# Layer 1 of a two-layer decoder: gate and up projections with features on partitions, four tiles at a time, a third pair of banks for the shared scores, and a reordered first pass

**Profiler page.** The page is one execution under the profiler, slowest core; times in us unless marked ns, Lnnn a source line. Parts: engine busy times, 40 slices in busy tenths (PEclk is TensorE's granted clock), DMA queues, the critical chain, the costliest instruction groups (busy, mean ns, idle before and its releaser), DMA issues.

```text
span 1722.7 us, 25511 instructions
## 1 busy us (share of the span) xinstructions
PE 1429.0 (83%) x9752; PEld 924.4 (54%) x9752; DVE 1120.9 (65%) x2569; ACT 686.2 (40%) x1274; POOL 121.4 (7%) x98
## 2 busy tenths in 40 slices
PE   4899999999999999999989999768985666665665
PEld 1766765765765665675676576447772222222343
DVE  4468467566755755746846756657675777775676
ACT  1353343434434334335335334213444666663111
POOL 2002001001100100200200200030000000000010
PEclk9999999999999999999999999979995555556786
DMA  9100000000000000000000003030002666772000
GB/s 345 49 5 5 16 4 5 10 10 6 10 10 6 10 10 6 10 10 5 1 17 4 5 10 105 19 103 7 7 5 58 132 129 140 134 134 57 7 6 13
DMA packets 160216, 70.11 MB, mean 41 GB/s; under 512 B 137696, under 2 KB 155488, under 8 KB 159584
## 3 DMA queue, kind: packets, MB, share of 16 engines
q1 hardware_dynamic: 158944, 68.13, 15.6%
q10 hardware_dynamic: 1152, 0.36, 0.1%
HBM read 29.67 MB, written 5.24 MB: 20 GB/s over the span
## 4 chain that ended last, share of the span: by engine, by line
PE 65%; DVE 20%; issue 7%; ACT 5%; POOL 1%; DMA 1%; SPq 0%; DVEq 0%; POOLq 0%; ACTq 0%
PE ps_p L1467 13%; PE ps_t L1483 12%; PE ps_t L1489 6%; PE ps_s L1663 6%; DVE w_moe L1390 5%; PE ps_o L1681 4%; PE ps_o L1523 4%; PE ps_s L1505 3%; PE ps_p L1505 3%; PE ps_o L1663 3%; PE ps_o L1637 2%; PE ps_s L1823 2%; PE ps_s L1851 2%; PE ps_o L1823 1%; ACT bigT L737 1%
## 5 line engine op out<-in xcount | busy, mean ns | idle before, releaser
L1483 PE MATMUL ps_t<-ident,probs 128*128 128x128 f32 x1072 | 168.7, 281 | 24.4 <-ACT probs L851 11.7
L737 ACT ACTIVATE probsT<-ps_t 128x512 f32<-128x512 f32 x232 | 137.1, 595 | 129.3 <-PE ps_t L1483 128.9
L1483 PEld LDWEIGHTS ps_t<-ident,probs 128*128 128x128 f32 x1072 | 131.4, 144 | 69.5 <-ACT probs L851 16.9
L765 ACT ACTIVATE probs<-probs 128x512 f32<-128x512 f32 x192 | 120.2, 626 | 104.5 <-DVE probs L994 104.4
L737 ACT ACTIVATE bigT<-ps_t 128x512 f32<-128x512 f32 (+1 forms) x160 | 85.5, 564 | 136.0 <-PE ps_t L1483 132.9
L1467 PE MATMUL ps_p<-w_qkv,xinT 128*128 128x512 f32 (+1 forms) x240 | 107.7, 574 | 31.1 <-DVE row_max L939 18.7
L1663 PE MATMUL ps_s<-w_moe,xbT 128*128 128x352 f32 x352 | 121.7, 470 | 5.3 <-DVE probs L1215 5.3
L1489 PE MATMUL ps_t<-ident_b 128*128 128x512 bf16 x432 | 123.8, 402 | 0.0
L1823 PE MATMUL ps_o<-keys2T,w_moe 48*128 48x512 bf16 x128 | 66.0, 617 | 57.0 <-ACT w_moe L887 56.6
L1390 DVE TENSOR_REDUCE w_moe<-ps_o 128x1 f32<-128x1024 f32 x64 | 78.3, 1223 | 44.4 <-PE ps_o L1823 44.4
L887 ACT ACTIVATE w_moe<-ps_o,w_moe 128x1024 int16<-128x1024 f32 x64 | 77.0, 1203 | 61.8 <-DVE w_moe L1392 60.8
(11 more groups left out here) (301 smaller groups left out, 2705.6 us busy)
## 6 DMA issues: line engine op xcount, KB each, us to landing
w_moe<-in_wT_gu SPq DMA_DIRECT2D x1, 5632.0 KB, 18.9
w_moe<-in_wT_down SPq DMA_DIRECT2D x1, 2816.0 KB, 25.7
w_qkv<-in_wT_qkv SPq DMA_DIRECT2D x1, 2048.0 KB, 9.3
w_out<-in_wT_out SPq DMA_DIRECT2D x1, 2048.0 KB, 19.1
keys<-keys2T SPq DMA_DIRECT2D x8, 256.0 KB, 2.1
keys2T<-keys SPq DMA_DIRECT2D x1, 2048.0 KB, 13.1
w_moe<-w_moe SPq DMA_TRANSPOSE x128, 2.7
w_qkv<-in_wT_qkv SPq DMA_DIRECT2D x2, 512.0 KB, 8.2
```

The lines of the kernel that those rows point to most:

```text
L737: nc.scalar.activation(dst, src.bitcast(BF16) if dst.dtype == BF16 else src, ACT.Copy)\
L765: nc.scalar.activation(probs[:, g % 4, :], probs[:, g % 4, :], ACT.Exp, scale=scale)\
L1483: ins = nc.tensor.transpose(dst[:, i * P:(i + 1) * P], src(i), ident_b[:] if bf else ident[:])
```

**Starting point.**

- median of three runs: 1724.72 us
- the profiled execution / its span: 1724.53 us / 1722.7 us
- busy over the span: TensorE 1429.0 us, weight loads 924.4, VectorE 1120.9, ScalarE 686.2, GpSimd 121.4
- last experts and change of layer, about: 1088 to 1165 us
- first pass, about: 1165 to 1310 us, 17.3 us a step in the middle
- second pass, about: 1310 to 1569 us, 31.5 us for 16 heads
- third pass, about: 1569 to 1723 us, 17.1 us a tile in the middle
- second pass, one head: exponential on ScalarE 1.20 us and 0.19 us to read its sum; transposing DMA 1.23 us in the queue of SyncE, 2.7 us to landing (median)

**Task.**

```python
def _L1_xattn_ref(x, cond, Wq, bq, Wkv, bkv, Wp, bp):     # 16 heads of 16 features
    q = (x @ Wq + bq).reshape(1, B * N, H, hd)
    kv = (cond @ Wkv + bkv).reshape(1, -1, 2, H, hd)       # all 1024 rows are keys of all 1024 queries
    q = _fq_sym(q * scale, axis=-1); k = _fq_sym(k, axis=-1); v = _fq_sym(v, axis=2)
    attn = jax.nn.softmax(jnp.einsum('bhqd,bhkd->bhqk', q, k), axis=-1)
    attn = _fq_unsigned(attn, axis=-1)
    return jnp.einsum('bhqk,bhkd->bhqd', attn, v)...@ Wp + bp
def _L1_ffn_ref(x, gate_w, up_w, down_w, gate_scale, up_scale, down_scale):   # 256 -> 768 -> 256
    def _quantized_matmul(x, w, scale):
        return jnp.einsum('bsi,io->bso', x, w.astype(jnp.float8_e4m3fn).astype(x.dtype)) * scale
    gate = jax.nn.silu(_quantized_matmul(x, gate_w, gate_scale))
    up = _quantized_matmul(x, up_w, up_scale)
    return _quantized_matmul(gate * up, down_w, down_scale)
x = _layernorm(x + _L1_attn_ref(...))                      # causal, 16 heads of 16
x = _layernorm(x + _L1_xattn_ref(x, ctx_2048, ...))
x = _layernorm(x + _L1_ffn_ref(x, ...))
```

**Modification.**

- In the third pass gate and up have the features on the partitions: for a block of 128 features the weights are stationary, and four tiles (512 rows) stream. There are 12 such blocks, six for each four tiles. The scales are then one number per partition, folded into the tanh and into two operations of VectorE that read PSUM directly. The product comes out as the down projection needs it, so its transposes go. Two of the four operations of each split go to ScalarE. The first four tiles are projected, normed and split ahead of the first block; the last four, beside the blocks.
- In the second pass the scores rotate over three pairs of banks.
- In the first pass some turns and projections change places; gate, up and down weights are all rounded there, a piece in each of the steps 2 to 10; the memsets go elsewhere. The shared values are quantised on VectorE in step 1 instead of on GpSimd before the pass, and the scales are loaded as 12 numbers per partition and waited for only ahead of the third pass.

```diff
-PIECES = KD * I1 // PIECE
-LAST_DVE = {0: ("gate", 0), 1: ("gate", 1), 2: ("gate", 2), 3: ("up", 0), 4: ("up", 1), 6: ("up", 2)}
+PIECES = [(name, j) for name in ("gate", "up", "down") for j in range(KD * I1 // PIECE)]
+ROUND_FROM = 2
...
+        def shared_scores(u):
+            return (ps_s, ps_o, ps_t)[u % 3]
+        def block_banks(b):
+            return ps_s if b % 2 == 0 else ps_o
...
-            sp.dma_start(s_gate1, row("L1_ffn_gate_scale", I1)).then_inc(ld_w["scales1"], 16)
-            sp.dma_start(s_up1, row("L1_ffn_up_scale", I1)).then_inc(ld_w["scales1"], 16)
+            sp.dma_start(scales1[:, 0:2, :], a["ffn_scales"]).then_inc(ld_w["scales1"], 16)
...
-            pool.wait_ge(v_scaled, 1)
-            pool.wait_ge(ld_values, 16)
-            nc.gpsimd.tensor_tensor(values, values, v_recip.unsqueeze(1).broadcast_to([P, TILES, D]), ALU.mult)\
...
 # ScalarE, third pass
+            def gate(b):
+                act.wait_ge(gate_up1, b + 1)
+                if b >= 2:
+                    act.wait_ge(gated1, b - 1)
+                nc.scalar.activation(tts[:, b % 2, :], block_banks(b)[:, 0, :], ACT.Tanh,
+                                     scale=scales1[:, 2, b % IB:b % IB + 1]).then_inc(tanhed1, 1)
+            def fuse_parts(b):
+                act.wait_ge(fused, b + 1)
+                nc.scalar.activation(fusep[b][:, 0, :], fuse[:, b % 2, :], ACT.Copy).then_inc(ffirst, 1)
+                act.wait_ge(frest, b + 1)
+                nc.scalar.activation(fusep[b][:, 1, :], tmpf[:, b % 2, :], ACT.Copy).then_inc(fsecond, 1)
...
 # VectorE
-                    if not project and e in LAST_DVE and debug > 3:
-                        round_fp8(*LAST_DVE[e])
+                    if not project and e == E - 4 and debug > 3:
+                        for lane in lanes:
+                            step(nc.vector.memset(lane.stack, 0.0))
...
             dve.wait_ge(ld_w["l1"], 16 * 9)
-            dve.wait_ge(ld_w["scales1"], 16 * 2)
...
-                if i < PIECES:
-                    round_fp8("down", i)
+                if i == 1:
+                    dve.wait_ge(ld_values, 16)
+                    nc.vector.tensor_tensor(values, values, v_recip.unsqueeze(1).broadcast_to([P, TILES, D]), ALU.mult)\
+                        .then_inc(v_quantised, 1)
...
+                if ROUND_FROM <= i < ROUND_FROM + len(PIECES):
+                    round_fp8(*PIECES[i - ROUND_FROM])
...
+            def gate_up_block(b):
+                banks, j = block_banks(b), b % IB
+                dve.wait_ge(tanhed1, b + 1)
+                nc.vector.scalar_tensor_tensor(gs[:, b % 2, :], tts[:, b % 2, :], 1.0, banks[:, 0, :], ALU.add,
+                                               ALU.mult).then_inc(gated1, 1)
+                dve.wait_ge(gated1, b + 1)
+                nc.vector.scalar_tensor_tensor(fuse[:, b % 2, :], gs[:, b % 2, :], scales1[:, 3, j:j + 1],
+                                               banks[:, 1, :], ALU.mult, ALU.mult).then_inc(fused, 1)
...
+            for b in range(2 * IB):
+                n, x = beside(b)
+                d = b - IB - 2
+                gate_up_block(b)
                 if n is not None:
+                    in5(n)
+                if d >= 0:
+                    in6(d)
+                fuse_rest(b)
+                if n is not None:
+                    out5(n)
+                if d >= 0:
+                    out6(d)
+                fuse_last(b)
+                if x is not None:
+                    x5_rest(x)
+                    x5_last(x)
...
 # TensorE, second pass
-                    psum = ps_s if u % 2 == 0 else ps_o
+                    psum = shared_scores(u)
...
-                    if u >= 2:
-                        pe.wait_ge(exp2, u - 1)
+                    if u == 2:
+                        turned("qs", LAST)
+                    if u >= 3:
+                        pe.wait_ge(exp2, u - 2)
...
 # TensorE, third pass
+            def gate_and_up(b):
+                half, j = b // IB, b % IB
+                if j == 0:
+                    pe.wait_ge(parts5, HT * (half + 1))
+                if b >= 2:
+                    pe.wait_ge(fused, b - 1)
+                for i, w in ((0, w_gate1), (1, w_up1)):
                     for k in range(KD):
                         for part in range(3):
+                            ins = nc.tensor.matmul(block_banks(b)[:, i, :], w[:, k, j * P:(j + 1) * P],
+                                                   x5p[:, part, k, half * HALF:(half + 1) * HALF],
+                                                   start=(k + part == 0), stop=(k == KD - 1 and part == 2))
                 ins.then_inc(gate_up1, 1)
...
+            for b in range(2 * IB):
+                n, x = beside(b)
                 if n is not None:
+                    out_turn(n)
+                gate_and_up(b)
+                if n is not None:
+                    out_project(n)
+                if x is not None:
+                    x5_turn(x)
+                if IB < b <= IB + HT:
+                    down(b - IB - 1)
+            for d in (LAST - 1, LAST):
+                down_blocks(d, ps_t[:, d % 2, 0:D], range(IB - 1))
+            down(HT)
+            down(HT + 1)
+            for d in (LAST - 1, LAST):
+                down_blocks(d, ps_t[:, d % 2, 0:D], [IB - 1]).then_inc(last_down, 1)
```

More of the change, by code:

```diff
@@ L125, with beside @@
 TURN_LAG = 6
-STEPS_A, STEPS_C = TILES + 3, TILES + 2
+STEPS_A = TILES + 3
 def at_a(i):
     return [n if 0 <= n < TILES else None for n in (i, i - 1, i - 2, i - 3)]
-def at_c(i):
-    return [n if 0 <= n < TILES else None for n in (i, i - 1, i - 2)]
+HT = TILES // 2
+HALF = HT * P
+STARTED = [("oq", 0), ("oq", 1), ("oq", 2), ("x5", 0), ("oq", 3), ("x5", 1), ("x5", 2), ("x5", 3)]
+def beside(b):
+    return HT + b if b < HT else None, HT + b - 1 if 1 <= b <= HT else None
 def transposes1():
@@ L142, in transposes1 @@
         p, s, q, r = at_a(i)
[L143 to L148, removed]
+        keys += [("x3", p), ("o1", q), ("qs", r)]
+        keys += [("p", None if s is None else G1 * s + g) for g in (0, 1)] + [("x4", q), ("qk0", p)]
+        keys += [("p", None if s is None else G1 * s + g) for g in (2, 3)] + [("qk1", p)]
+    keys += STARTED
+    for j in range(IB):
+        n, x = beside(j)
+        keys += [("oq", n), ("x5", x)]
     return [(key, n) for key, n in keys if n is not None]
@@ L155, in projections1 @@
         p, s, q, r = at_a(i)
-        keys += [("out1", q), ("q1", p), ("k1", p), ("v1", p), ("q2", q)]
+        keys += [("q1", p), ("out1", q), ("k1", p), ("v1", p), ("q2", q)]
     keys += [("av", t) for t in range(TILES)]
-    for i in range(STEPS_C):
-        a, g, d = at_c(i)
-        keys += [("out2", a), ("down", d)]
+    keys += [("out2", t) for t in range(TILES)] + [("down", t) for t in range(HT + 2)]
     return [(key, n) for key, n in keys if n is not None]
@@ L313, in decoder @@
         over = Region(w_moe)
-        s_gate1, s_up1 = over.take(I1), over.take(I1)
+        scales1 = over.take(4, IB)
         e2 = over.take(2, TILES * P)
@@ L500, in decoder @@
                  v_wide=rest.take(nv1), att=att[:], attT=attT[:], x4T=xaT[:], q2=rest.take(D), stack=stack,
-                 max2=rest.take(2, H1), x5=xb[:], x5T=xbT[:], x5p=rest.take(3, KD, P, dt=BF16), fuse=rest.take(I1),
-                 fuseT=rest.take(IB, P), fusep=rest.take(3, IB, P, dt=BF16), x6=xc[:]),
-            Lane(sem, 1, xinT=outs.take(KD, P), qk_pad=pads(freed.take(2 * H1 * PAD)),
+                 max2=rest.take(2, H1), x6=xc[:]),
+            Lane(sem, 1, xinT=outs.take(KD, P), qk_pad=pads(v_all[:, 0:2 * H1 * PAD]),
                  qkT=bigT[:, 8:16, :], v_wide=rest.take(nv1), att=dups.take(D), attT=dups.take(KD, P),
                  x4T=outs.take(KD, P), q2=rest.take(D), stack=stack_of(keys.take(H1 * STK // 2)),
[L506 to L512, removed]
-        ffn_down = flat(ropes[:])
-        tmp5, tmpf = free.take(KD, P), free.take(FWB, P)
+                 max2=rest.take(2, H1), x6=free.take(D))]
+        ffn_down = flat(ropes[:])
+        x5p = freed.take(3, KD, TILES * P, dt=BF16)
+        homes = [Region(keys2T[:].rearrange("p a b c -> p (a b c)").bitcast(F32)), Region(turn_words),
+                 Region(flat(w_qkv1))]
+        fusep = [homes[b // 5].take(3, HALF, dt=BF16) for b in range(2 * IB)]
+        tmp5 = free.take(LANES, D)
+        tts, gs, fuse, tmpf = squares, ropes[:, 0:2, :], probs[:, 0:2, :], probs[:, 2:4, :]
         N4, N5, N6 = (Norms(sem, f"_{n}", *zip(*((r, rest.take(6), rest.take(2), rest.take(1)) for r in pair)))
@@ L518, in decoder @@
         assert nv1 >= (H1 - 1) * (HD1 + 1) + WIDE
-        for used in (rest, freed, outs, keys, dups, free):
+        for used in (rest, freed, outs, keys, dups, free, *homes):
             assert used.at <= used.ap.shape[-1]
@@ L709, in _ @@
                 power1(N4, t)
[L710 to L715, removed]
+            for N in (N5, N6):
```

(128 more changed lines are left out.)

200 lines of the change are left out of this document (70 added, 130 removed).

**Estimate beforehand.** The prediction took four stretches as bound differently: the second pass by waits for banks, the third by VectorE and its chain with TensorE. Savings of 49 + 36 + 10 + 8 + 2 = 105 us gave 1620 us, range 1588 to 1655.

**After the run.** Faster: a run takes 7.0% less time than it did.

The kernel takes 1604.01 us (median of four runs, 1601.04 to 1605.64) against 1724.86 us before: a ratio of 0.9296, 95% interval 0.9279 to 0.9312. The profiled executions span 1601.9 and 1722.7 us, 120.8 us apart.

The account below looks back on a forecast made before the run.

Parts of the forecast that it names:

- Second pass: Second pass: a third pair of score banks ends the wait for banks; 128 heads times 0.38 us give 49 us.
- The first half: Second pass: two heads cost 3.92 us in a wait for the same pair of banks; a third pair removes it.
- The second half: Second pass: without the bank wait VectorE's maxima are left as the limit, taken as 1.58 us a head.
- a slower transpose under a denser stream: Second pass, danger: the transposing DMA slows, so heads keep 1.97 us; part of the 1735 us case, slower 0.03.
- Third pass: Third pass: 48 transposes, evictions and VectorE work go; about 110 instead of 153 us, counted as 36 us.
- The tail: Third pass: the part after the twelve blocks, put at 18 us.
- with some waiting: Third pass: allowance for waiting, by which about 110 instead of 153 us was counted as only 36 us.
- The 10 us before the last norm: Third pass: 10 us in which GpSimd stands still, left in as unchanged.
- Last experts: Last experts: six pieces of 2.6 us leave VectorE, which sets their pace there; 8 us saved.
- First pass: First pass: bound by TensorE, it takes the rounding pieces in VectorE's idle time; 2 us saved.
- Change of layer: Change of layer: the 8.5 us scales wait goes, the 5 us rounding shrinks, VectorE gains the quantising; 10 us saved.
- The way to a slower kernel that was named: Second pass keeps 1.97 us a head, third gains nothing, first-pass rounding costs 10 us more: 1735 us; slower 0.03.

**Why the prediction was right, and where its terms were off.**

The change saves 121 us: third pass 48.6 us, second pass 43.7 us, the stretch from the last experts to the end of the first pass 29.6 us. The causes are these. In the second pass each head waited for one of two pairs of score banks, and a third pair ends that: alone, in the kernel before, it took 52.7 us off. In the third pass about 17 us come with less work on VectorE and 31 us with the schedule of four tiles at a time. In the last experts six roundings on VectorE had kept TensorE waiting, and its clock fell. The forecast of 1620 us (measured: 1604.0) named these stretches rightly. Its terms missed by -5.3, +12.6 and +9.6 us, and that the first offsets part of the others is luck.

**Second pass: 49 us were forecast, 43.7 came.** The reading was that each head waits for one of two pairs of score banks, and that a third pair leaves VectorE's maximum as the limit at 1.58 us a head. The first half is shown: with the third pair alone in the kernel before, first to last maximum fell from 250.3 to 199.6 us, and the whole kernel by 52.7 us. The second half failed. The forecast counted a transpose by the 1.23 us that it takes in the queue, and not by its 2.7 us to landing inside a loop. The new limit was not VectorE but a loop through the transposing DMA: the value matmuls stand in TensorE's program four heads behind the scores, and TensorE waited there for the transpose, while the next scores stood behind them. The weight loads of the value matmuls waited 118.5 us for transposes from 1300 to 1480 us. With six heads of lag and six buffers the same pass took 182.8 us (1.44 us a head, no DMA in the chain of waits) instead of 206.3, and the kernel 1579.7 us; lag and buffers were raised together, not apart. So 1.58 was too much for VectorE and, for another reason, slightly too little for the kernel (1.62). That the third pair alone gave 1.57 us a head is luck: there too TensorE waited for transposes. That the DMA engines were busy at 0.92 was no limit: they gave a transpose every 1.44 us in the run with more lag.

**What the forecast did not see at all: the transposes became slower.** They land after 3.3 us in the median instead of 2.7. It had named a slower transpose under a denser stream as a danger; the density is hardly the reason, as with the third pair alone they came every 1.57 us and landed after 2.8. Moving their buffers back to 6,144 bytes from the start of their region (the change had left them at 96) brought 2.7 us back, the pass down from 206.3 to 199.1 us, and the kernel to 1594.3 us. That is 7 us of the second pass, more than the 5 us by which its term was missed.

**Third pass: 36 us were forecast, 48.6 came.** The blocks were sized well: 20 us to the first block (20.4), six blocks of 6.5 us (36.9 us together), six of 5.5 (35.2 us), which by the trace end at 1517.7, 1554.6 and 1589.8 us. The tail was put at 18 us and took 12.1, so the parts came to 104.6 us and not 110; and 7 of the 43 us between 153 and 110 had been held back "with some waiting", which did not come. These two make up the 12.6 us. The 10 us before the last norm, in which "GpSimd stands still", were taken to stay. The chain of the kernel before shows 10.19 us of "issue" between two operations of GpSimd; the timeline shows what GpSimd waited for, and what VectorE and TensorE did meanwhile:

```profile
1713.57 4.00 PE L1877 MATMUL ps_p<-w_qkv,w_out 128*128 128x256 bf16 x18 [3.22 <-DVE w_out L1300]
1719.21 0.15 DVE L1287 TENSOR_SCALAR w_moe<-w_moe 128x1 f32<-128x1 f32 x1
1719.44 0.55 POOL L705 TENSOR_TENSOR w_moe<-w_moe,neg_half 128x1 f32<-128x1 f32 x1 [10.23 <-DVE w_moe L1287]
```

The last tile was being split, projected down at the lower clock and normed, so this was work and no stall. That such work stays was right: from the last tanh to the end it takes 17.1 us before and 18.3 us after, where six tiles are written out in it and not two.

The 48.6 us themselves: with most of VectorE's old work put back into the new layout (96.4 us busy, 104.0 before, 70.5 after) the pass took 122.0 us, so about 17 us are VectorE's load and 31 us the schedule. The forecast had counted on both without telling them apart. It had no term for the clock, which rose from 0.75 to 0.81 in the pass. Gate and up stream the same 73,728 columns before and after (192 matmuls of 384, 144 of 512), and TensorE is busy with them for 48.0 and 39.2 us; what the clock has of the 31 us no run shows. Putting back only the copies of the gated product cost 4.7 us for 10.2 us of work.

**Last experts: 8 us were forecast, 12.8 came.** With the six pieces of rounding put back there they took 47.5 us instead of 34.5, so the cause is shown. The forecast had the wait right and left out the clock. TensorE waited 8.2 us for VectorE, and after the change not at all (us in total, times, longest, in the kernel before):

```profile
PE ps_s L1663 <- DVE probs L1215: 5.3, 5, 2.2
PE ps_o L1663 <- DVE probs L1215: 2.9, 2, 2.3
```

The other 4.6 us are the same 148 matmuls, which took 38.05 us before and 33.48 after. Of these the lower clock has about 3 us, an estimate from two groups of four matmuls that took 2.71 and 2.55 us where four take 1.35 at 1.00, and from three transposes; the rest was not followed up. Behind the first waits the clock was at the lower level for some 6 us (window, length, busy us of TensorE, weight loads, VectorE, ScalarE and GpSimd, PEclk, DMA share, GB/s):

```profile
1096.00:1102.00 6.00, 1.77 (x6) 0.68 (x4) 5.58 (x14) 0.63 (x2) 0.00 (x0) 0.95 0.00 0
1102.00:1108.00 6.00, 5.40 (x11) 3.02 (x11) 5.62 (x14) 0.81 (x2) 0.00 (x0) 0.50 0.00 0
```

Four matmuls of one shape, ahead of the fall and after it:

```profile
1093.79 1.35 PE L1663 MATMUL ps_o<-w_moe,xbT 128*128 128x352 f32 x4
1102.23 2.71 PE L1663 MATMUL ps_o<-w_moe,xbT 128*128 128x352 f32 x4 [2.27 <-DVE probs L1215]
```

With the roundings put back both came again: 8.2 us of waiting, and 38.3 us for the matmuls.

**First pass: 2 us were forecast, 3.8 came.** That VectorE has idle time for the pieces is shown: taking six of them out again gave 1.6 us. With all nine pieces there and the quantising of the values, the pass is still 3.8 us shorter. Three things differ and were not told apart: the first step no longer holds a rounding slowed by GpSimd, the order is changed, and the clock, which was at the lower level for most of the first 14 us before (0.52 in this row; 0.71 in the first 5.8 us and 0.96 in the rest after):

```profile
1155.87:1170.30 14.43, 10.52 (x51) 7.22 (x52) 9.56 (x12) 2.72 (x5) 3.83 (x2) 0.52 0.01 1
```

**Change of layer: 10 us were forecast, 13.0 came.** By the traces the wait for the scales (VectorE idle for 7.3 us until they landed) is gone and the first causal scores follow the last norm by 4.8 us instead of 17.8. The forecast charged VectorE's quantising to this stretch; its three operations, 4.7 us, run in the first pass instead. TensorE's idle time (11.8 us of 17.8 before, 1.0 of 4.8 after) goes with the wait, and its clock in the stretch rises from 0.62 to 1.00. No run undid this part alone.

The way to a slower kernel that was named did not occur: the second pass kept none of its old 1.97 us a head, and the rounding did not hold the first pass.

**What to carry to other kernels.**

When a buffer wait is taken away, follow the next loop through to its end, a DMA's time to landing and the place of its consumer in the engine's program included: the busiest engine is only the limit if every loop gives it enough heads in flight. A gap that the chain calls "issue" is not yet a stall; look in the timeline for what the engine waited for before leaving it in a sum. Moving work off an engine pays only where it is in the way: here six roundings were worth 13 us in one stretch and cost 1.6 us in another. And a wait of TensorE can cost more than itself: of those 13 us, 8.2 were waiting and about 3 the lower clock behind it.

**What the runs showed of the hardware.**

- The place of its buffers changes a transposing DMA's time: 2.7 us to landing at 6,144 bytes into the region, 3.3 us at 96, with the same shape; 10 us of the kernel.
- TensorE's clock after a wait: in the last experts of the kernel before it was busy for 1.77 of 6 us, and then had 0.50 for the next 6 us; four matmuls of 128x352 float32 took 2.71 us there instead of 1.35. In the changed kernel it does not wait there and keeps 1.00.
- The DMA share can pass 1 (105.6% of 16 engines), so 0.92 is no proof of a full DMA.
- VectorE beside GpSimd: the same rounding operation of VectorE (128x512 float32 to fp8), in the kernel before, alone and while GpSimd quantised the values:

```profile
L1197 DVE TENSOR_SCALAR w_out<-w_out x6: 420/420/422, 1094.7 to 1115.7; 128x512 fp8e4<-128x512 f32 x6
L1197 DVE TENSOR_SCALAR w_out<-ropes x1: 5153/5153/5153, 1152.9 to 1152.9; 128x512 fp8e4<-128x512 f32 x1
```

  From the same buffer (`ropes`), in the changed kernel, it takes 0.42 us as well. It took 5.15 us next to this operation of GpSimd, which itself took longer than the two beside it (4.50 and 1.94 us):

```profile
1150.62 7.14 POOL L699 TENSOR_SCALAR w_moe<-w_moe 128x2048 f32<-128x2048 f32 x1
```

  The Trainium skill, "GPSIMD Engine Reference", section "Specifications", says that GpSimd shares its SBUF interfaces with VectorE, with contention for VectorE's instructions that are in a mode with two ports or have two inputs in SBUF. This one has a single input, and no row shows its mode; that the two slow each other, the trace shows for it (5.15 against 0.42 us). On VectorE the same quantising operation takes 1.23 us in the changed kernel.
